# Closing the first phase's blocks beside the second phase's tiles, and loading the down weights later

## The chip, the cores and the metric

The kernel runs on one core of one Trainium2 chip. The metric is device time in microseconds (us) of that core, the median of the timed runs.

Engines are named as in the profile: PE (TensorE, matrix products), PEld (its weight loads), DVE (VectorE), ACT (ScalarE), POOL (GpSimd), SP (SyncE, which only issues transfers here). SBUF is the on-chip memory, PSUM holds the results of products.

## The reference

The input `x` is 4 x 1024 rows of 128 channels, 4096 tokens, here 32 blocks of 128. Two layers stand one behind the other, each with a layernorm ahead of it, a layernorm behind it and a residual sum:

```python
x = x + _layernorm(attn(_layernorm(x), weight))      # 16 heads, softmax over 1024 rows
x = x + _layernorm(ffn(_layernorm(x), ...))
```

The second is a mixture of experts. A block `h = x + layernorm(x) @ attn_w.T` comes first, then for each token `t` (the normalised row of `h`):

```python
logits = t @ gate_w.T                                # 8 experts
top_vals, top_idx = top_k(logits, 2)
rw = softmax(top_vals)                               # weights of the two choices
for e in range(8):
    oe = (silu(t @ gate_proj[e].T) * (t @ up_proj[e].T)) @ down_proj[e].T
    out = out + comb[:, e:e+1] * oe                  # comb: rw where e was chosen, else 0
return h + out
```

All is float32; the inner width of an expert is 512.

## The kernel before

**Attention** takes the first 1040 us of the span: 16 iterations (`ITERS`) of two head pairs, written for all engines by hand with semaphores. Beside the later ones, finished blocks go through the residual sum, the layernorms and the logits, and the routing of the first phase is worked out (`route_first` on DVE, in iterations 13 to 15; a copy of the ranks on ACT in `row_work`, L1115).

**Two phases of expert tiles.** Routing sorts the two choices of each token by expert and cuts them into tiles of 128 rows. The first phase holds blocks 0 to 13 (`SPLIT` = 14), the second blocks 14 to 31. An expert's last tile may be partly empty, so there are 2n + 7 tiles for n blocks: 35 and 43, together 78 (`NTILE`). The second phase is routed beside the tiles of the first (`route_second`).

**One tile** takes these steps. POOL gathers its 128 rows from HBM (`rows<-zn_dram`, L761). PE transposes them (L1057). ACT writes them twice (L1204, rows_t and rows_hi) and DVE makes their low part (L1743, rows_lo). PE forms gate and up with six products of 512 columns (L1047), ACT takes silu (L1192), DVE multiplies (L1727, inner). PE transposes that (L1018), ACT copies it (L1197), PE applies the down weights (L1027), DVE copies the result out (L1734, y_sb), and POOL scatters it to HBM by the row of its choice (`back_dram<-y_sb`, L765).

**Order.** Each engine runs its own list of steps: `each_tile` calls `step` for j from -4 to 79, and in step j an engine does its part of tile j + 4 (transpose), j + 3 (rows_lo), j + 2 (gate/up), j + 1 (inner), j (inner's transposes) and j - 1 (down, y). Steps up to 35 (`STATIC_STEPS` = 36) are written out; steps 36 to 71 are a loop of four steps a round on PE, ACT and DVE; the rest is written out again. PE reads the experts of its tiles from a packed list, once a step in the written-out part and once in four in the loop (L1010). POOL's steps are all written out: in step j it gathers tile j + 4 and scatters tile j - 4.

**Beside the tiles.** DVE has side rows at steps -4 to 12 (`side_rows`): the last eight blocks of attention, in two halves of four (blocks 24 to 27 and 28 to 31), go through residual sums (`residual`), `moments` (mean and variance) and `normalise`. The inverse root of a variance is formed by POOL (`root`, two instructions, L609 and L611); `ROOT_BEFORE_STEP` says ahead of which of POOL's steps. In a step DVE does inner, y, the side rows, and rows_lo last. Steps 15 to 30 hold the routing of the second phase; chunks of its one-hot lists (`hot_chunk`) are made at steps 22 to 27.

**Weights.** SP loads the split gate and up weights (`gu_hi`, `gu_lo`, six transfers) and the down weights (`down_sb`, 2 MB, L551) as buffers come free at the end of attention; the first gate/up product waits for all seven on one semaphore (L1043).

**The tail.** When every scatter has landed (L577), SP loads the rows of both choices for all 32 blocks (`back`), in six groups (`END`: 4, 4, 6, 6, 8 and 4 blocks). DVE forms the weights of the two choices (L1747 to L1751, with an Exp on ACT, L1213). For each group ACT scales the first choice (L1219), DVE adds the second one scaled (L1759) and then the first (L1763) and takes moments; POOL forms the root; ACT normalises (L1229), POOL adds to x_sb (L775) and SP stores. The last group is normalised and added by DVE itself (L1768, L1769).

## Time and profile before

| | |
|---|---|
| median of 3 runs | 1335.45 us (1335.4 to 1335.67) |
| the profiled execution | 1336.58 us |
| its span, first to last instruction | 1334.8 us |
| PE busy | 1246.4 us (93%) |
| DVE busy | 1113.4 us (83%) |
| ACT busy | 1114.0 us (83%) |
| POOL busy | 347.4 us (26%) |
| mean granted clock of PE | 0.981 |

A share of the span is a mean over stages with different limits. Times in the profile count from the first instruction. The granted clock is given as a share of 2.4 GHz; 0.5 is 1.2 GHz. Issues of transfers are shown with the engine that makes them (SPq is SP's queue).

### The profile page before, as it was taken

The page shows a single profiled execution, that of the slowest core. Times are in us where ns is not written, and L with a number is a line of the kernel's source. Part 1 is how long each engine was busy: PE and PEld are TensorE (multiplying, and loading weights), DVE is VectorE, ACT ScalarE, POOL GpSimd, SP SyncE. Part 2 cuts the span into 40 slices and gives each one's busy share as a digit, 9 for nine tenths or more (in the row PEclk, how much of TensorE's full clock was granted, in tenths as well). Part 3 has the DMA queues.
Part 4 walks back from the last instruction along what each step waited for, and adds up shares of the span by engine and source line. Part 5 has one row for each costly group of instructions (what it writes and reads, how often), then busy time and mean ns, then how long its engine had stood idle before and what let it go on. Part 6 is the DMA issues. An engine that isn't in the chain of part 4 may idle for free.

```text
span 1334.8 us, 22376 instructions
## 1 busy us (share of the span) xinstructions
PE 1246.4 (93%) x6901; PEld 969.8 (73%) x6902; DVE 1113.4 (83%) x2063; ACT 1114.0 (83%) x1033; POOL 347.4 (26%) x391
## 2 busy tenths in 40 slices
PE   2799999999999999999999999999999799999960
PEld 1577777777777777777777777777777688888850
DVE  6888888889999999999999989899999766744448
ACT  4899999999999999999999999999998466666645
POOL 6500000000111111211202021000036477676735
PEclk9999999999999999999999999999999899999985
DMA  7422211222222315241323342121215321111124
GB/s 179 151 42 39 34 31 31 63 64 40 56 58 54 76 40 119 73 100 26 88 45 70 77 100 51 32 38 31 50 19 194 142 65 48 39 52 46 46 76 138
DMA packets 53988, 90.88 MB, mean 68 GB/s; under 512 B 12768, under 2 KB 33376, under 8 KB 52768
## 3 DMA queue, kind: packets, MB, share of 16 engines
q1 hardware_dynamic: 48928, 79.80, 25.9%
q0 software_dynamic: 4992, 10.23, 2.7%
q8 instruction: 35, 0.57, 0.2%
q14 instruction: 33, 0.27, 0.1%
HBM read 34.54 MB, written 20.84 MB: 41 GB/s over the span
## 4 chain that ended last, share of the span: by engine, by line
PE 90%; DVE 5%; DMA 1%; issue 1%; POOL 1%; ACT 1%; SPq 0%; DVEq 0%; ACTq 0%
PE ps_acc L829 39%; PE ps_acc L836 17%; PE ps_acc L850 9%; PE ps_s L805 8%; PE ps_s L1047 8%; PE ps_acc L1027 5%; PE ps_acc L1018 3%; DVE acc L1256 1%; DVE e_hi L1564 1%; PE ps_acc L871 1%; PE ps_acc L1057 1%; DVE stats L1246 1%; PE ps_acc L885 1%; DMA back<-back_dram 0%; DVE e_lo L1576 0%
## 5 line engine op out<-in xcount | busy, mean ns | idle before, releaser
L1576 DVE TENSOR_TENSOR e_lo<-e_full,e_hi 128x2048 fp32r<-128x2048 f32 x256 | 592.9, 2316 | 60.0 <-ACT e_hi L1150 55.7
L1142 ACT ACTIVATE e_full<-ps_s 128x2048 f32<-128x2048 f32 x256 | 481.9, 1882 | 70.3 <-PE ps_s L805 57.7
L829 PE MATMUL ps_acc<-e_hi,val_hi 128*128 128x512 f32 x1024 | 430.9, 421 | 0.0
L829 PE MATMUL ps_acc<-e_hi,val_lo 128*128 128x512 f32 x1024 | 403.0, 394 | 0.0
L1150 ACT ACTIVATE e_hi<-e_full 128x1536 fp32r<-128x1536 f32 x256 | 381.1, 1489 | 8.5
L836 PE MATMUL ps_acc<-e_lo,val_hi 128*128 128x512 f32 x1024 | 274.8, 390 | 0.0
L829 PEld LDWEIGHTS ps_acc<-e_hi,val_hi 128*128 128x128 f32 x1024 | 192.6, 188 | 91.6 <-issue 55.8
L836 PEld LDWEIGHTS ps_acc<-e_lo,val_hi 128*128 128x128 f32 x1024 | 192.8, 188 | 41.7
L829 PEld LDWEIGHTS ps_acc<-e_hi,val_lo 128*128 128x128 f32 x1024 | 193.3, 189 | 33.4
L1305 DVE SCALAR_TENSOR_TENSOR acc<-ps_acc,z_inv,acc 128x128 f32<-128x128 f32 (+1 forms) x512 | 143.9, 343 | 2.3
L850 PEld LDWEIGHTS ps_acc<-w_all,ctx_t 128*128 128x128 f32 x1024 | 133.6, 191 | 11.7 <-issue 1.6
L805 PE MATMUL ps_s<-stack_r,stack_l 32*128 32x512 f32 x1024 | 130.4, 499 | 12.4 <-ACT e_full L1142 10.0
L676 POOL TENSOR_TENSOR var_res<-mv_res,eps_rows 128x2 f32<-128x2 f32 x24 | 5.0, 209 | 525.4 <-DVE mv_res L1320 525.4
L1564 DVE CAST e_hi<-e_full 128x512 fp32r<-128x512 f32 x256 | 117.9, 461 | 26.3 <-ACT e_full L1142 14.6
L850 PE MATMUL ps_acc<-w_all,ctx_t 128*128 (+1 forms) x1024 | 134.5, 274 | 1.2 <-ACT ctx_t L1100 1.2
L1727 DVE TENSOR_TENSOR inner<-silu_g,ps_s 128x512 f32<-128x512 f32 x78 | 53.5, 686 | 71.2 <-ACT silu_g L1192 71.1
L1192 ACT ACTIVATE silu_g<-ps_s 128x512 f32<-128x512 f32 x78 | 46.6, 597 | 78.8 <-PE ps_s L1047 78.5
L805 PEld LDWEIGHTS ps_s<-stack_r,stack_l 32*128 32x128 f32 x1024 | 49.3, 183 | 74.5 <-issue 47.2
L765 POOL DMA_INDIRECT back_dram<-y_sb,row_of x78 | 80.4, 1031 | 43.0 <-DVE y_sb L1734 29.7
L761 POOL DMA_INDIRECT rows<-zn_dram,token_of x78 | 77.1, 988 | 29.8 <-issue 21.8
L1027 PE MATMUL ps_acc<-down_sb,inner_t 128*128 x624 | 82.8, 276 | 0.7 <-DVE y_sb L1734 0.7
L1027 PEld LDWEIGHTS ps_acc<-down_sb,inner_t 128*128 128x128 f32 x624 | 75.8, 192 | 1.0 <-issue 1.0
(202 smaller groups left out, 1167.9 us busy)
## 6 DMA issues: line engine op xcount, KB each, us to landing
stack_l<-xt SPq DMA_DIRECT2D x256, 64.0 KB, 2.4
stack_r<-xt SPq DMA_DIRECT2D x256, 64.0 KB, 2.4
gu_chunk<-gu_w SPq DMA_DIRECT2D x16, 256.0 KB, 3.6
gu_dram<-gu_chunk_hi SPq DMA_DIRECT2D x16, 256.0 KB, 2.9
gu_dram<-gu_chunk_lo SPq DMA_DIRECT2D x16, 256.0 KB, 3.2
gu_hi<-gu_dram SPq DMA_DIRECT2D x4, 1024.0 KB, 4.9
gu_lo<-gu_dram SPq DMA_DIRECT2D x2, 2048.0 KB, 7.4
val_hi<-xn_dram SPq DMA_DIRECT2D x6, 512.0 KB, 3.6
```

The costliest lines, as they stand in the source:

```text
L765: pool.indirect_dma_start(back_dram[int(n >= TILES[0])][:], bass.IndirectOffsetOnAxis(row_of[:, n:n + 1], 0), y_sb[n % UNROLL], None).then ...
L805: last = pe.matmul(ps_s[:, u, :], stack_l[par][32 * u:32 * u + 32, s * P:(s + 1) * P], stack_r[par][32 * u:32 * u + 32, half * HALF:(half ...
L829: pe.matmul(ps_acc[half][:, head, :], v[par][:, s, :], e_hi[k % RING][:, u, :], start=(i == 0 and head not in begun), stop=False)
L836: last = pe.matmul(ps_acc[half][:, head, :], val_hi[par][:, s, :], e_lo[k % RING][:, u, :], start=False, stop=(i == 3 and u >= 2))
L850: last = pe.matmul(ps_acc[half][:, head, n * P:(n + 1) * P], ctx_t[:, head, half, n * P:(n + 1) * P], head_weights(it, par, head), start=T ...
L1027: last = pe.matmul(ps_y, inner_t[s % 2][:, n * P:(n + 1) * P], down_sb[:, bass.ds(down_e, 1), n, :].rearrange("p a c -> p (a c)"), start=( ...
L1047: last = pe.matmul(ps_gu[s % 2][:, part, :], row[s], w[:, bass.ds(gu_e, 1), cols].rearrange("p a f -> p (a f)"), start=(n == 0), stop=(n = ...
L1142: act.activation(e_full[:, k % 2], ps_s[:], ACT.Exp, scale=SCALE).then_inc(exp_done, 1)
L1150: act.activation(e_hi[k % RING][:, 0:ACT_UNITS, :], e_full[:, k % 2, 0:ACT_UNITS, :], ACT.Copy).then_inc(hi_act, 1)
L1305: ins = dve.scalar_tensor_tensor(rows_sum, ps[:, head, n * P:(n + 1) * P], z_inv[:, head, half * 4 + n:half * 4 + n + 1], rows_sum, ALU.mu ...
L1564: dve.tensor_copy(hi[:, ACT_UNITS:, :], full[:, ACT_UNITS:, :]).then_inc(hi_dve, 1)
L1576: dve.tensor_tensor(lo[:], full, hi[:], ALU.subtract).then_inc(split_done, 1)
```

## The change

1. **Down weights.** They get a semaphore of their own (`down_loaded`). SP issues their load when the first gather has landed; the first gate/up product waits for the six other transfers only, and the first down product for the down weights.
2. **The head's order on DVE.** In steps below 0, rows_lo is made ahead of the side rows. The side rows of steps -4 to -1 move: the last rows of the second half to step -3, the residual sum of the first half to -2, moments of the first half to -1 (with the residual sum of the second half, which was there), the sum with mix_sb to 0.
3. **Tiles written out.** `STATIC_STEPS` = `NTILE + 2`: no loop is left on PE, ACT and DVE, and PE reads the packed experts in each step.
4. **The first phase's 14 blocks are closed beside the second phase's tiles.** Their choices' weights begin in attention (a difference on DVE, an Exp on ACT) and are done at step 42. SP loads their rows (`back_first`, two transfers of 14 blocks) when the first 35 tiles' scatters have landed. From step 43 on, seven pairs of blocks take four steps each on DVE; POOL forms the root of a pair ahead of the gather of its step 46, 50, ... 70; SP stores each pair.
5. **The tail** closes the other 18 blocks, in groups of 4, 4, 6 and 4 (`END`); `back` moves to the place of gu_hi. The difference of the second phase's choices is formed at step 31.

```diff
-END = tuple(slice(n, m) for n, m in zip((0, 4, 8, SPLIT, 20, 28), (4, 8, SPLIT, 20, 28, NT)))
+END = tuple(slice(n, m) for n, m in zip((SPLIT, 18, 22, 28), (18, 22, 28, NT)))
+PAIRS = SPLIT // 2
+END_ROOT = LAST_ROOT + PAIRS
+CLOSE_AT = 43
-STATIC_STEPS = 36
+STATIC_STEPS = NTILE + 2
-NWEIGHTS = 7
+NWEIGHTS = 6
...
             def load_down(experts):
-                sp.dma_start(down_sb[:, experts], down_w[:, experts]).then_inc(weights_loaded, 16)
+                sp.dma_start(down_sb[:, experts], down_w[:, experts]).then_inc(down_loaded, 16)
...
             sp.wait_ge(pv_done, 8 * NPAIR - 2)
+            sp.wait_ge(rows_loaded[0], 16)
             load_down(slice(0, 8))
...
+            for u in range(UNROLL):
+                sp.wait_ge(y_stored[u], 16 * len(range(u, TILES[0], UNROLL)))
+            for k in range(TOPK):
+                sp.dma_start(back_first[k][:], back_dram[0][k * SPLIT * P:(k + 1) * SPLIT * P, :].rearrange("(n p) c -> p n c", p=P)
+                             ).then_inc(first_back_loaded, 16)
+            for q in range(PAIRS):
+                sp.wait_ge(first_out_ready, q + 1)
+                sp.dma_start(out[2 * q * P:(2 * q + 2) * P, :].rearrange("(n p) c -> p n c", p=P), x_sb[:, 2 * q:2 * q + 2, :]
+                             ).then_inc(out_stored, 16)
...
+                if (q := (j - CLOSE_AT - 3) // 4) in range(PAIRS) and j == CLOSE_AT + 4 * q + 3:
+                    root(slice(2 * q, 2 * q + 2), LAST_ROOT + q)
                 if (n := j + LOOK) < NTILE:
...
-                if u == 0 or isinstance(it, int):
+                if u == 0 or j == SECOND_PACK:
...
                     if isinstance(j, int) and j == 0:
                         pe.wait_ge(head_added, 4 * NPAIR)
+                        pe.wait_ge(down_loaded, 16)
...
                         act.activation(ranks_sb[:], ps_ranks[0], ACT.Copy).then_inc(ranks_copied, 1)
+                        act.wait_ge(gap_ready, 1)
+                        act.activation(comb[1][:, BLOCKS[0]], tmp[:, BLOCKS[0]], ACT.Exp).then_inc(gap_exp, 1)
...
+            def weigh_choices(i):
+
+                n = BLOCKS[i]
+                dve.wait_ge(gap_exp, i + 1)
+                done(dve.tensor_scalar(comb[0][:, n], comb[1][:, n], 1.0, None, ALU.add))
+                done(dve.reciprocal(comb[0][:, n], comb[0][:, n]))
+                dve.tensor_tensor(comb[1][:, n], comb[1][:, n], comb[0][:, n], ALU.mult).then_inc(comb_ready, 1)
+                dve.wait_ge(comb_ready, i + 1)
+
+            def close_pair(q, stage):
+
+                pair = slice(2 * q, 2 * q + 2)
+                if stage == 0:
+                    dve.wait_ge(first_back_loaded, 16 * TOPK)
+                    for k in range(TOPK):
+                        for n in range(pair.start, pair.stop):
+                            ins = dve.scalar_tensor_tensor(acc[:, n, :], back_first[k][:, n, :], comb[k][:, n:n + 1], acc[:, n, :],
+                                                           ALU.mult, ALU.add)
+                        done(ins)
+                if stage == 1:
+                    moments(acc, pair)
+                if stage == 3:
+                    done(normalise(in_acc, acc, pair, LAST_ROOT + q))
+                    dve.tensor_tensor(x_sb[:, pair, :], x_sb[:, pair, :], acc[:, pair, :], ALU.add).then_inc(first_out_ready, 1)
+
+            def close_first(j):
+
+                if j == CLOSE_AT - 1:
+                    weigh_choices(0)
+                if CLOSE_AT <= j < CLOSE_AT + 4 * PAIRS:
+                    close_pair((j - CLOSE_AT) // 4, (j - CLOSE_AT) % 4)
...
-                if j == -4:
+                if j == -3:
                     last_rows(second_half)
-                if j == -3:
+                if j == -2:
                     residual(first_half, 0)
-                if j == -2:
+                if j == -1:
                     moments(x_sb, first_half)
-                    dve.wait_ge(mix_copied, NITEM - 1)
-                    done(dve.tensor_tensor(acc[:, TAIL_GATE:TAIL_MIX, :], acc[:, TAIL_GATE:TAIL_MIX, :], mix_sb[:], ALU.add))
-                if j == -1:
                     residual(second_half, 1)
                 if j == 0:
                     moments(x_sb, second_half)
+                    dve.wait_ge(mix_copied, NITEM - 1)
+                    done(dve.tensor_tensor(acc[:, TAIL_GATE:TAIL_MIX, :], acc[:, TAIL_GATE:TAIL_MIX, :], mix_sb[:], ALU.add))
...
+                now = step_no(it, u)
+                if now is not None and now < 0:
+                    split_rows()
+                if now is not None:
                     side_rows(now)
                     route_second(now)
+                    close_first(now)
+                if now is None or now >= 0:
+                    split_rows()
```

## Rows read from the trace of the kernel before

**Rows 1.** The chain that ended last, shares of the span by engine.

```profile
PE 90%; DVE 5%; DMA 1%; issue 1%; POOL 1%; ACT 1%; SPq 0%; DVEq 0%; ACTq 0%
```

**Rows 2.** Busy time by stretches, after the line that names the columns.

```profile
core 0: us, PE busy (x) PEld busy (x) DVE busy (x) ACT busy (x) POOL busy (x), PEclk, DMA share, GB/s
1045.60:1061.49 15.89, 12.28 (x50) 9.29 (x51) 12.71 (x49) 6.95 (x16) 7.34 (x10) 0.68 0.05 14
1115.56:1118.38 2.82, 2.82 (x20) 2.52 (x19) 2.40 (x7) 1.84 (x6) 2.21 (x3) 1.00 0.15 47
1134.31:1149.74 15.43, 15.43 (x126) 13.85 (x125) 13.69 (x32) 10.95 (x25) 11.10 (x9) 1.00 0.22 44
1155.64:1169.76 14.12, 14.12 (x96) 12.60 (x95) 6.99 (x18) 9.21 (x22) 10.77 (x12) 1.00 0.15 48
1172.76:1276.49 103.73, 103.25 (x685) 90.47 (x684) 45.45 (x108) 66.15 (x146) 72.72 (x74) 1.00 0.17 47
```

**Rows 3.** Timeline of the head: start us, us, engine, line, [idle before <-releaser].

```profile
1033.57 0.43 SPq L551 DMA_DIRECT2D down_sb<-down_w  x1
...
1040.28 1.25 POOL L761 DMA_INDIRECT rows<-zn_dram,token_of  x1 [0.80 <-issue]
...
1047.09 0.45 PE L1057 MATMUL ps_acc<-ident,rows 128*128 128x128 f32 x1 [4.08 <-issue]
...
1049.90 0.79 PE L1047 MATMUL ps_s<-gu_hi,rows_hi 128*128 x1 [0.93 <-DVE rows_lo L1743]
...
1061.20 0.29 DVE L1743 TENSOR_TENSOR rows_lo<-rows_t,rows_hi 128x128 fp32r<-128x128 f32 x1
```

**Rows 4.** Timeline of the tail, DVE and then POOL.

```profile
1297.99 1.14 DVE L1759 SCALAR_TENSOR_TENSOR acc<-back,comb,acc 128x128 f32<-128x128 f32 x4 [5.25 <-DMA back<-back_dram]
...
1305.11 1.66 DVE L1759 SCALAR_TENSOR_TENSOR acc<-back,comb,acc 128x128 f32<-128x128 f32 x6
...
1309.57 1.66 DVE L1759 SCALAR_TENSOR_TENSOR acc<-back,comb,acc 128x128 f32<-128x128 f32 x6
...
1320.73 1.13 DVE L1759 SCALAR_TENSOR_TENSOR acc<-back,comb,acc 128x128 f32<-128x128 f32 x4
...
1325.92 4.70 DVE L1256 TENSOR_SCALAR acc<-acc,mv,rstd 128x128 f32<-128x128 f32 x4 [1.27 <-POOL rstd L611]
1330.66 0.69 DVE L1769 TENSOR_TENSOR x_sb<-x_sb,acc 128x512 f32<-128x512 f32 x1
...
1325.86 1.80 POOL L775 TENSOR_TENSOR x_sb<-x_sb,acc 128x768 f32<-128x768 f32 x1
1327.95 2.34 POOL L775 TENSOR_TENSOR x_sb<-x_sb,acc 128x1024 f32<-128x1024 f32 x1 [0.29 <-ACT acc L1229]
```

**Rows 5.** DMA: GB/s in 40 slices of 1020 to 1062; gathers of 1150 to 1290.

```profile
GB/s 8 16 0 0 0 101 218 421 476 172 437 421 453 421 375 421 374 437 468 437 374 468 437 258 78 8 0 0 0 62 0 0 62 0 0 0 0 0 0 55
...
rows<-zn_dram,token_of POOLq DMA_INDIRECT x43, 2.5
```

**Rows 6.** Timeline of POOL in the tiles, and two transposes on PE.

```profile
1066.58 1.13 POOL L761 DMA_INDIRECT rows<-zn_dram,token_of  x1 [0.19 <-issue]
...
1069.05 0.20 POOL L609 TENSOR_TENSOR var<-mv,eps_rows 128x2 f32<-128x2 f32 x1
1069.33 0.71 POOL L611 TENSOR_TENSOR rstd<-var,minus_half 128x2 f32<-128x2 f32 x1
...
1069.67 0.14 PEld L1057 LDWEIGHTS ps_acc<-ident,rows 128*128 128x128 f32 x1 [0.43 <-DMA rows<-zn_dram,token_of]
...
1134.88 1.44 POOL L765 DMA_INDIRECT back_dram<-y_sb,row_of  x1 [0.90 <-DVE y_sb L1734]
...
1155.44 0.97 POOL L761 DMA_INDIRECT rows<-zn_dram,token_of  x1 [6.78 <-DVE row_of L1488]
1156.71 1.07 POOL L765 DMA_INDIRECT back_dram<-y_sb,row_of  x1 [0.30 <-issue]
...
1159.66 0.27 PE L1057 MATMUL ps_acc<-ident,rows 128*128 128x128 f32 x1
```

More of the change, by code:

```diff
@@ L215, in build @@
         down_sb = at(88 * K, "down_sb", [P, E, FB, C])
-        back = [at((104 + 16 * k) * K, f"back{k}", [P, NT, C]) for k in range(TOPK)]
+        back = [at((24 + 16 * k) * K, f"back{k}", [P, NT, C]) for k in range(TOPK)]
+        back_first = [at((10 + 7 * k) * K, f"back_first{k}", [P, SPLIT, C]) for k in range(TOPK)]
         silu_g, inner, inner_t = ([at((104 + 4 * k + 2 * i) * K, f"{name}{i}", [P, F])[:] for i in range(2)]
@@ L325, in build @@
         weights_loaded = sem("weights_loaded")
+        down_loaded = sem("down_loaded")
         gu_chunk_loaded = sem("gu_chunk_loaded")
@@ L383, in build @@
         bias_ready = sem("bias_ready")
+        first_back_loaded = sem("first_back_loaded")
+        first_out_ready = sem("first_out_ready")
         back_loaded = [sem(f"back_loaded{i}") for i in range(NEND)]
@@ L421, in each_tile @@
             for j in range(-LOOK, STATIC_STEPS):
-                step(j // UNROLL, j % UNROLL)
-            with eng.Fori(STATIC_STEPS // UNROLL, NTILE // UNROLL - 1) as it:
-                for u in range(UNROLL):
-                    step(it, u)
-            for j in range((NTILE // UNROLL - 1) * UNROLL, NTILE + 2):
                 step(j // UNROLL, j % UNROLL)
@@ L590, in _ @@
                 sp.dma_start(out[n.start * P:n.stop * P, :].rearrange("(n p) c -> p n c", p=P), x_sb[:, n, :]).then_inc(out_stored, 16)
-            sp.wait_ge(out_stored, 16 * NEND)
+            sp.wait_ge(out_stored, 16 * (PAIRS + NEND))
         @block.gpsimd
@@ L770, in _ @@
                 if i < NEND:
-                    root(END[i], LAST_ROOT + i)
+                    root(END[i], END_ROOT + i)
                 if i >= 2:
@@ L1008, in step @@
                     pe.wait_ge(pack_ready, 2)
-                if u == 0 or isinstance(it, int):
-                    packs[0] = pe.value_load(pack[int(j is None or j >= SECOND_PACK)][0:1, bass.ds(it + 1, 1)]).with_bounds(min_val=0, max_val=E ** PACKED - 1)
+                if u == 0 or j == SECOND_PACK:
+                    packs[0] = pe.value_load(pack[int(j >= SECOND_PACK)][0:1, bass.ds(it + 1, 1)]).with_bounds(min_val=0, max_val=E ** PACKED - 1)
                 down_e = pe.snap(expert_of(u, -1)) if down_tile else None
@@ L1209, in _ @@
             each_tile(act, step)
-            act.wait_ge(gap_ready, 1)
-            act.activation(comb[1][:], tmp[:], ACT.Exp).then_inc(gap_exp, 1)
+            act.wait_ge(gap_ready, 2)
+            act.activation(comb[1][:, BLOCKS[1]], tmp[:, BLOCKS[1]], ACT.Exp).then_inc(gap_exp, 1)
             def scale(i):
-                act.wait_ge(comb_ready, 1)
+                act.wait_ge(comb_ready, 2)
                 act.wait_ge(back_loaded[i], 16 * TOPK)
@@ L1501, in route_first @@
                     picked_sums(0, r - 10)
+                if r == 13:
+                    dve.tensor_tensor(tmp[:, BLOCKS[0]], top[1][:, BLOCKS[0]], top[0][:, BLOCKS[0]], ALU.subtract).then_inc(gap_ready, 1)
                 if r == 16:
@@ L1719, in route_second @@
                         make_pack(1, stage)
+                if j == LISTS_AT + 2:
+                    dve.tensor_tensor(tmp[:, BLOCKS[1]], top[1][:, BLOCKS[1]], top[0][:, BLOCKS[1]], ALU.subtract).then_inc(gap_ready, 1)
             def step(it, u):
@@ L1734, in step, with split_rows @@
                     dve.tensor_copy(y_sb[s], ps_y).then_inc(y_ready, 1)
-                if (now := step_no(it, u)) is not None:
+                def split_rows():
+                    if t := tile(it, u, LOOK - 1):
+                        i, s, j = t
+                        dve.wait_ge(rows_t_ready, 2 * j + 2)
+                        need(dve, gu_psum, j - UNROLL + 1)
+                        dve.tensor_tensor(rows_lo[s], rows_t[s], rows_hi[s], ALU.subtract).then_inc(rows_lo_ready, 1)
+                now = step_no(it, u)
+                if now is not None and now < 0:
+                    split_rows()
+                if now is not None:
                     side_rows(now)
                     route_second(now)
-                if t := tile(it, u, LOOK - 1):
-                    i, s, j = t
-                    dve.wait_ge(rows_t_ready, 2 * j + 2)
-                    need(dve, gu_psum, j - UNROLL + 1)
-                    dve.tensor_tensor(rows_lo[s], rows_t[s], rows_hi[s], ALU.subtract).then_inc(rows_lo_ready, 1)
-            each_tile(dve, step)
-            dve.tensor_tensor(tmp[:], top[1][:], top[0][:], ALU.subtract).then_inc(gap_ready, 1)
-            dve.wait_ge(gap_exp, 1)
-            done(dve.tensor_scalar(comb[0][:], comb[1][:], 1.0, None, ALU.add))
-            done(dve.reciprocal(comb[0][:], comb[0][:]))
-            dve.tensor_tensor(comb[1][:], comb[1][:], comb[0][:], ALU.mult).then_inc(comb_ready, 1)
-            dve.wait_ge(comb_ready, 1)
+                    close_first(now)
+                if now is None or now >= 0:
+                    split_rows()
+            each_tile(dve, step)
+            weigh_choices(1)
             for i in range(NEND + 1):
@@ L1765, in _ @@
                 if 1 <= i < NEND:
-                    negative_bias(END[i - 1], LAST_ROOT + i - 1)
+                    negative_bias(END[i - 1], END_ROOT + i - 1)
             n = END[-1]
-            done(normalise(in_acc, acc, n, LAST_ROOT + NEND - 1))
+            done(normalise(in_acc, acc, n, END_ROOT + NEND - 1))
             dve.tensor_tensor(x_sb[:, n, :], x_sb[:, n, :], acc[:, n, :], ALU.add).then_inc(last_out_ready, 1)
```

## The prediction

> **What bounds the kernel now.** I read the chain of waits first, then busy time by stretches, then each stretch in order of time. PE holds 90% of the chain [rows 1], nearly all of it in attention, which the change leaves alone but for two small operations. So I look at three places: the head of the expert tiles (about 1040 to 1061 us), the 78 tiles, and the tail behind the last of them.
>
> In the tiles PE is the bound: in the stretch of five tiles from 1155.64 it is busy for all 14.12 us, 2.824 a tile, and in the 36 tiles of the rolled loop for 103.25 of 103.73, while DVE is busy for 45.45, 1.26 a tile [rows 2]. In the head PE waits: its first transpose of gathered rows starts at 1047.09 after 4.08 us idle, though that gather was issued at 1040.28, and the first gate/up product starts at 1049.90 [rows 3]. In the tail PE is done, and DVE, POOL and ACT close 32 blocks; DVE works nearly without a break from 1297.99 to its last add at 1330.66 [rows 4], 3.5 us before the span ends.
>
> **The sum is made on the profiled execution**: span 1334.8, its own time 1336.58, and the median of the timed runs 1335.45. I take the differences found in the span from the median.
>
> **Tail.** END has four groups of 4, 4, 6 and 4 blocks in place of six with 32 blocks. The first three have sizes that stand in the rows: two of 4 from 1297.99 to 1305.11, 7.12 us, and one of 6 from 1305.11 to 1309.57, 4.46. The last of 4 begins at 1320.73 in before; its normalise begins at 1325.92 and waits at the end for POOL's root, 5.19 us in all. That gives 16.8 us from the first block landed to the last normalise, where before takes 27.9. The normalise of four blocks took 4.70 us: POOL adds 768 and then 1024 columns to x_sb beside it (1.80 and 2.34 us), and DVE ends 0.33 us after POOL [rows 4]. In the changed kernel 512 and 768 columns are left for POOL there, by these rows about 1.4 + 1.8 and the gap of 0.29 between them, so I take 3.8 us. The last add and the store behind it are the same. Gain 11.1 + 0.9 = 12.0 us. If POOL does not hold the normalise, it takes what four such operations take at the pace of the other DVE rows, 1.14 [rows 4], and the gain is 14.7; if it still takes 4.70, 11.1. Fewer bytes are read back, with the first group unchanged in size, so its landing stays; the earlier weights of choices stand beside the last scatter and gain nothing.
>
> **Loop.** The 36 steps of the rolled loop take 103.73 us; 36 at 2.824 are 101.7 [rows 2]. Written out, they gain 2.1 us. The straight steps hold one load of the packed experts each and run at 2.824 all the same. The rows give no gain beyond this and no loss; fetching more code could cost, and the stretch of straight code from 1155.64 with PE busy throughout says that it is hidden there.
>
> **Head.** Gate/up parts and down weights are issued in one row, down last, at 1033.57 [rows 3]; the engines move some 430 GB/s until about 1045 [rows 5]. The 2048 KB of down are 4.9 us of that, so without them the stream is through at about 1040.2, when the first gather is issued. A gather alone lands 2.5 us after its issue [rows 5], here at about 1043. PE is then ready with its transpose some 3.9 us earlier. DVE is next late: it adds the last heads until 1045.6, and from there to the end of the fifth tile's rows_lo at 1061.49 it is busy for 12.71 of 15.89 us [rows 2, 3]. The change puts rows_lo ahead of the side rows and moves those back by a step, but drops none of them, so at most 3.2 us can go from this stretch. A few handshakes stay: I take 2.5. From below, if DVE meets new waits on silu or on POOL's roots (each root moves with its moments), 0.5. The down weights, issued at about 1043.3, need their 4.9 us and the start, and land at about 1051. The first down product follows the first tile's gate/up at half the clock, silu, inner and transposes behind DVE's side rows, by my estimate at about 1055; each us that the weights come later than that is lost. Gathers 1 to 3 are beside this load and may land late by as much as the first does now, 4.3 us; tiles 2 and 3 wait for DVE anyway. SP holds nothing else behind its new wait but the tail's zn stores, due tens of us later.
>
> **Closing 14 blocks beside the tiles.** Per pair DVE has in four steps: four scaled adds (1.14 us for four [rows 4]), two moments, nothing, and a normalise and an add. The heaviest step is 1.26 + 1.14 = 2.40 us of DVE. The step from 1115.56 has DVE busy for just 2.40 and PE for all of 2.82 [rows 2]: hidden. The steps of one-hot chunks have DVE busy for 13.69 us in five and take 15.43, 3.09 each: if the scaled adds act like these, 0.27 x 7 = 1.9 us.
>
> POOL is tighter. A tile costs it a gather and a scatter, 72.72 / 74 = 0.98 us each in the loop [rows 2], and a gap of 0.30 behind each [rows 6], 2.57 of the 2.82. A root of two adds 0.20 + 0.71 and its gaps, 1.2 us, and takes the place of one gap of 0.3: 4 x 2.57 + 0.9 = 11.2 a pair, against 4 x 2.82 = 11.3. It keeps up, barely. Its root is placed two steps behind the moments. So was the root ahead of tile 8's gather, issued at 1066.58: PE waited 0.43 for that one [rows 6], with a root of six blocks. Two blocks are shorter in moments and root, so I expect no wait; 0.43 x 7 = 3.0 bounds it. Scatters beside one-hot work took 1.44 [rows 6] instead of 0.98; if two operations a pair stretch so, POOL needs 12.1, and 0.8 x 7 = 5.6 us come up, less the lead that it has, above 1 us. I take 0.7 for all of this, with bounds of 0 and 4.5.
>
> SP loads the first phase's rows back (1.8 MB) once tile 34's scatter has landed. The gathers then under way may be late by up to 4.3 us as in the head. Tile 35's gather landed 1.8 us ahead of its transpose at 1159.66 [rows 6], and POOL gains 0.25 a tile, so 4.0 us nine tiles on: nothing to 0.3, taken as nothing. Seven stores of 128 KB are as small as two gathers each. On SP the loads of the tail stand behind the seven pairs; the last of these is due at step 70, eight steps ahead of the last tile's copy of y. In attention one Exp on ACT and one subtract on DVE are new, 0.2 us each by the nearest small row [rows 6], beside PE's products: nothing, or 0.4 if not.
>
> **Sum:** 12.0 + 2.1 + 2.5 - 0.7 = 15.9 us less: 1335.45 - 15.9 = 1319.5 us.
>
> **Rivals.** First, POOL becomes the bound of the second phase. For it: 11.2 of 11.3, and the 1.44. Against: the lead, and DVE's work here is lighter than one-hot chunks. Costs 4.5 instead of 0.7: 1323.3.
> Beside it stands a rule of the Trainium skill ("SBUF — State Buffer", section "Who interferes with whom"): DVE and GpSimd share one port pair, which one of them holds for a whole instruction while the other stops, and a normalise of DVE's kind can hold it. The trace agrees at the tail, with the 4.70 us normalise; in the tiles the rule would have each pair's normalise hold up POOL's gathers, which is this rival's time.
>
> Second, the tail gives more: POOL's adds come late or early enough to leave the normalise alone, 14.7 instead of 12.0, and DVE loses all 3.2 in the head. Against: root, adds and normalise follow each other as before. 1335.45 - 14.7 - 2.1 - 3.2 + 0.7 = 1316.2.
>
> Third, the head gains nothing: the first gather still lands behind gate/up parts, or the side rows that stand one step later make DVE as late as now. For it: the stream's end at 1040.2 is an estimate, right at the issue, and DVE is the bound anyway. 1335.45 - 12.0 - 2.1 + 0.7 = 1322.0.
>
> Fourth, slower: closing makes PE wait once a pair, and each wait brings its clock down. In the stretch from 1045.60 the mean clock is 0.68, so 10.2 of 15.89 us at 1.2 GHz (half), after the idle of 4.08; in the tiles' stretches it is 1.00, 2.4 GHz [rows 2]. If the gather behind each root left PE idle like that, seven stretches of 10.2 us at half the clock would cost 5.1 each, 35.7 in all: 1354. From the fourth on the gain of 16.6 is gone. Against: the wait of 0.43 at 1069.67 is the nearest case to a pair's root, a tenth of that idle.
>
> **Chances.** Forecast 0.62, first rival 0.13, second 0.10, third 0.11, fourth 0.03, and 0.01 that gain and loss cancel. The range takes in the first three: 1315.0 to 1324.5. What a measurement of this kernel can tell from no change is about 0.2%, 2.7 us: faster 0.96, same 0.01, slower 0.03.
>
> **What would show it.** Right: the first transpose at about 1043 with no more than 1 us idle; y copies 2.82 us apart through what was the loop, and in the steps of closing too; no DVE wait on first-phase rows; some 21 us from the first END group's scaled adds to the last add. Wrong: PE waiting on gathers every fourth tile, POOL without idle through the second phase, a normalise over 4 us at the end, or a granted clock under 1.00 among the tiles.

## The result and the profile after

The changed kernel takes 1317.96 us, the median of four runs (1317.7 to 1318.25), against 1335.43 us (1335.27 to 1335.67) for the kernel before beside it: 17.5 us less, a ratio of 0.9868 with a 95% interval of 0.9856 to 0.988. The forecast was 1319.5, in a range of 1315.0 to 1324.5. The profiled execution has a span of 1316.2 us, 18.6 less than before's; before's was 1.1 us above the median of its runs, so most of the difference between 18.6 and 17.5 lies in which execution was profiled.

Where the 18.6 us went is read off the copies of y, DVE's `y_sb<-ps_acc` rows. Each column is the time from one mark to the next in the two profiled executions.

| stretch | before | after | less |
|---|---|---|---|
| start to the copy of y of tile 0 | 1059.85 | 1057.77 | 2.1 |
| tile 0 to tile 34 | 109.91 | 109.20 | 0.7 |
| tile 34 to tile 71 | 106.73 | 104.88 | 1.85 |
| tile 71 to the last tile | 14.77 | 14.73 | 0.0 |
| last copy of y to the end | 43.58 | 29.67 | 13.9 |

First, busy time by stretches in the kernel after, which answers [rows 2]: the same part of the head, five tiles at the same time (now tiles 30 to 35, before 29 to 34), the stretch that was the rolled loop (tile 35 to 71), the one step in it that is longer, and the five behind that.

```profile
core 0: us, PE busy (x) PEld busy (x) DVE busy (x) ACT busy (x) POOL busy (x), PEclk, DMA share, GB/s
1045.60:1061.49 15.89, 12.43 (x61) 10.15 (x62) 13.94 (x55) 6.98 (x15) 8.16 (x10) 0.89 0.33 128
1155.64:1169.76 14.12, 14.12 (x97) 12.61 (x96) 6.44 (x16) 9.21 (x22) 10.76 (x12) 1.00 0.16 51
1169.80:1271.85 102.05, 101.82 (x685) 90.64 (x684) 64.17 (x188) 66.34 (x146) 76.86 (x86) 1.00 0.28 75
1181.08:1184.36 3.28, 3.05 (x20) 2.44 (x19) 1.27 (x3) 1.90 (x6) 2.67 (x3) 1.00 0.84 233
1184.36:1198.47 14.11, 14.11 (x96) 12.60 (x95) 8.54 (x26) 9.21 (x22) 8.73 (x11) 1.00 0.15 40
```

The 36 steps take 102.05 us instead of 103.73, with PE busy for all but 0.23 of it, though DVE has 64.17 us of work there instead of 45.45. The exception is the fourth line: 3.28 us, with the DMA engines busy for 0.84 of it.

The head after, on SP, POOL, PE and DVE, answers [rows 3]:

```profile
1042.98 0.33 SPq L553 DMA_DIRECT2D down_sb<-down_w  x1
...
1040.23 1.25 POOL L777 DMA_INDIRECT rows<-zn_dram,token_of  x1 [0.80 <-issue]
...
1042.96 0.33 PE L1074 MATMUL ps_acc<-ident,rows 128*128 128x128 f32 x1
...
1046.07 0.49 PE L1064 MATMUL ps_s<-gu_hi,rows_hi 128*128 x1 [1.49 <-DVE rows_lo L1795]
...
1050.28 0.33 PE L1074 MATMUL ps_acc<-ident,rows 128*128 128x128 f32 x1 [2.56 <-DMA rows<-zn_dram,token_of]
...
1051.48 0.29 DVE L1795 TENSOR_TENSOR rows_lo<-rows_t,rows_hi 128x128 fp32r<-128x128 f32 x1 [1.09 <-ACT rows_hi L1223]
```

The first transpose has lost its idle time of 4.08 us and starts 4.1 us earlier, the first gate/up product 3.8 earlier. Then comes a wait that before did not have: the gathers of tiles 2 and 3, issued at 1043.04 and 1044.29, land 7.19 and 7.38 us later, when the down weights are nearly through. PE stands for 2.56 us, and DVE for 1.09 behind it.

The tail after, DVE and then POOL, answers [rows 4]:

```profile
1293.43 1.14 DVE L1816 SCALAR_TENSOR_TENSOR acc<-back,comb,acc 128x128 f32<-128x128 f32 x4 [5.96 <-DMA back<-back_dram]
...
1296.72 1.10 DVE L1816 SCALAR_TENSOR_TENSOR acc<-back,comb,acc 128x128 f32<-128x128 f32 x4
...
1304.29 1.13 DVE L1816 SCALAR_TENSOR_TENSOR acc<-back,comb,acc 128x128 f32<-128x128 f32 x4
...
1308.88 3.56 DVE L1275 TENSOR_SCALAR acc<-acc,mv,rstd 128x128 f32<-128x128 f32 x4 [1.36 <-POOL rstd L625]
1312.47 0.69 DVE L1826 TENSOR_TENSOR x_sb<-x_sb,acc 128x512 f32<-128x512 f32 x1
...
1308.81 3.03 POOL L791 TENSOR_TENSOR x_sb<-x_sb,acc 128x512 f32<-128x512 f32 x2
```

From the first scaled add to the last normalise it takes 15.45 us where before took 27.93. The last normalise still runs beside POOL's adds and takes 3.56 us.

### The profile page after: what moved, and what is told of

It reads as the page before. It is cut to its first block, busy times and chain, and to the rows that moved or that the text cites. A ratio compares the mean times of both kernels' runs of the same rounds, so it can differ in the third digit from the quotient of the medians.

```text
span 1316.2 us, 22098 instructions
## 1 busy us (share of the span) xinstructions
PE 1242.2 (94%) x6901; PEld 968.8 (74%) x6901; DVE 1118.8 (85%) x2098; ACT 1104.4 (84%) x1006; POOL 345.1 (26%) x399
## 4 chain that ended last, share of the span: by engine, by line
PE 85%; DVE 6%; issue 2%; DMA 2%; POOL 1%; ACT 1%; SPq 0%; DVEq 0%; ACTq 0%
PE ps_acc L845 37%; PE ps_acc L852 17%; PE ps_acc L866 8%; PE ps_s L821 8%; PE ps_s L1064 6%; PE ps_acc L1044 5%; PE ps_acc L1034 2%; DMA rows<-zn_dram,token_of 1%; DVE e_lo L1597 1%; DVE e_hi L1585 1%; DVE acc L1275 1%; PE ps_acc L887 1%; PE ps_acc L1074 1%; DVE stats L1265 1%; ACT e_full L1161 1%
## 5 line engine op out<-in xcount | busy, mean ns | idle before, releaser
L821 PE MATMUL ps_s<-stack_r,stack_l 32*128 32x512 f32 x1024 | 130.4, 499 | 12.9 <-ACT e_full L1161 10.4
```

Of the source, the lines that this page charges most:

```text
L821: last = pe.matmul(ps_s[:, u, :], stack_l[par][32 * u:32 * u + 32, s * P:(s + 1) * P], stack_r[par][32 * u:32 * u + 32, half * HALF:(half ...
```

## Experiments

All medians stand here together. The kernel before had a median of 1335.4 to 1335.9 us in each group of runs; "first y" and "tile 35 to 71" are from the profiled execution.

| run | edit | median, us (runs) | first y | tile 35 to 71 |
|---|---|---|---|---|
| changed kernel, first | | 1317.96 (1317.7 to 1318.25) | 1057.77 | 102.05 |
| e5 | the same again | 1317.82 (1316.45 to 1318.55) | 1057.76 | 102.1 |
| e3 | before, loop written out | 1332.66 (1332.43 to 1332.99) | 1059.64 | 101.60 |
| e6 | before, down weights later | 1335.72 (1335.23 to 1336.35) | 1059.79 | 103.8 |
| e1 | down weights at the old place | 1319.45 (1318.63 to 1320.02) | 1058.44 | 102.0 |
| e2 | down weights behind the 4th gather | 1317.91 (1317.16 to 1318.98) | 1057.04 | 102.0 |
| e12 | an experts' load in each step | 1319.13 (1317.72 to 1319.26) | 1058.54 | 102.4 |
| e4 | rows back in seven pairs | 1317.52 (1317.33 to 1318.64) | 1057.82 | 101.60 |
| e9 | no closing beside the tiles | 1317.57 (1317.26 to 1319.14) | 1057.63 | 101.60 |
| e10 | a second power for each pair | 1322.54 (1321.94 to 1322.97) | 1057.76 | 106.67 |
| e7 | tail's adds moved | 1316.99 (1315.5 to 1317.21) | 1057.93 | 101.95 |
| e8 | e2, e4 and e7 joined | 1317.17 (1315.61 to 1320.35) | 1057.13 | 101.6 |
| e11 | best | 1315.87 (1315.18 to 1316.1) | 1057.23 | 101.60 |

**e5, the same kernel again.**

> The changed kernel as it stands, again, beside the three kernels below. It should give 1318.0 us as before, and its spread tells what the comparisons with it can carry: if single runs lie as far apart as 1317.2 to 1319.0, the head's landings differ from run to run, and differences under some 0.7 us between variants are read from the traces and not from the medians.

The same median, and single runs 2.1 us apart, where the first four lay 0.6 apart. So an edit's price under about 1 us is taken from the traces below.

**e3, the loop alone.** The kernel before with its `Fori` replaced by the straight loop, and with the load of the packed experts kept to one step in four, as the changed kernel has it:

```
-STATIC_STEPS = 36
+STATIC_STEPS = NTILE + 2
...
-            with eng.Fori(STATIC_STEPS // UNROLL, NTILE // UNROLL - 1) as it:
...
-                if u == 0 or isinstance(it, int):
+                if u == 0 or j == SECOND_PACK:
```

Point 3 of the change says that PE reads the packed experts in each step; its diff, like this one, has it read them in one step of four.

> The kernel before with one edit: the rolled loop of 36 steps is written out, everything else stays. Theory (the rolled loop costs 2.1 us by its 103.73 us against 36 x 2.824): 1333.3 us, steps of 2.82 us throughout. Rival (straight code pays as much elsewhere, in fetching it, and the loop's cost is hidden): 1335.2 to 1335.6.

It measured 2.9 us less. The stretch of the loop:

```profile
1171.75:1273.36 101.61, 101.61 (x685) 90.72 (x685) 45.81 (x109) 66.37 (x146) 72.61 (x74) 1.00 0.19 50
```

PE has no idle time left, and the loop accounts for 103.73 - 101.61 = 2.1 us. With the step into the loop (tile 34 to 35: 3.00 us in before, 2.82 here) it is 2.3. A further 0.43 lies at one straight step, tile 17 to 18: 4.13 us in before and in e6, 3.69 to 3.74 in the written-out kernels but e12. The loop's theory holds, and its term was too small by what that step gave. A further 0.2 us is at the first copy of y.

**e12, the load of the packed experts.** In the changed kernel, `if u == 0 or j == SECOND_PACK:` ahead of the load on PE becomes `if True:`.

> The changed kernel with the load of the packed experts on PE put back into every step (before had one in each straight step; the change left one in four). Theory (step 17 to 18 took 4.13 us in before and 3.69 after because PE's load stands open behind its wait for the window sums): the copies of y of tiles 17 and 18 lie 4.1 us apart again, the other steps stay at their length (2.82 us where they had it), and the time is 0.4 us more, about 1318.3 us. Rival (that step is shorter for another reason, such as the fetching of code around the loop): it stays at 3.7 us and the time at 1317.8 us. Second rival (the rolled loop's 0.25 us for each four steps came from these loads and not from the loop's end): the steps from tile 35 on grow by 0.06 us or more, and the time is 1320 us.

Tile 17 to 18 took 3.96 us and not 4.1, so the loads make about 0.27 of the 0.43, and the other 0.16 stays open. The steps from tile 40 on keep 2.82 us: what the loop lost, about 0.25 us for each four steps, came from the loop itself and not from these loads. The median of 1319.13 is more than the first theory gave; the trace has 0.8 us of that in the head (below, on the clock) and 0.36 at the step of tile 39, which waits behind the rows' load (3.64 us against 3.28).

**e6, the down weights alone.** The kernel before with the one wait ahead of the down weights, and PE's first down product waiting for them:

```
             sp.wait_ge(pv_done, 8 * NPAIR - 2)
+            sp.wait_ge(rows_loaded[0], 16)
             load_down(slice(0, 8))
```

> The kernel before with one edit: the down weights are issued when the first gather has landed; the side rows keep their old order, the loop and the tail stay. Theory (both parts of the head are needed: in the old order rows_lo stands behind 3.7 us of side rows on DVE and begins at 1049.4 us however early the gather lands): the first transpose moves to about 1043 us, the first gate/up product stays near 1049.8, the first copy of y within 0.3 us of before, time 1335.2 to 1335.8; worse by up to 1 us if the late gathers of tiles 2 and 3 meet PE. Rival (the earlier gather alone gives the head's gain): first copy of y 2.1 us earlier, 1333.4 us.

```profile
1044.59 0.30 PE L1060 MATMUL ps_acc<-ident,rows 128*128 128x128 f32 x1 [1.62 <-issue]
...
1049.87 0.79 PE L1050 MATMUL ps_s<-gu_hi,rows_hi 128*128 x1 [3.54 <-DVE rows_lo L1746]
...
1049.34 0.29 DVE L1746 TENSOR_TENSOR rows_lo<-rows_t,rows_hi 128x128 fp32r<-128x128 f32 x1
```

The first transpose is 2.5 us earlier than in [rows 3], and nothing comes of it, as the theory said, though the gather landed at 1044.49 and not at 1043: PE's wait of 4.08 us ahead of the transpose is now one of 3.54 us ahead of the product, because rows_lo stands behind 3.7 us of side rows on DVE. 1335.72 against 1335.87 us for before in the same group: no gain.

**e1, the new order of side rows without the later down weights.** The changed kernel without that one wait.

> The changed kernel with one line taken out: SP no longer waits for the first gather, so the down weights are issued behind the gate/up parts as before; the new order of side rows stays. Theory (the head's gain comes from the first gather landing 3.9 us earlier): the first transpose goes back to about 1047 us and the first copy of y comes some 2.1 us later, so 1320.1 us or a little more (up to 1320.8, if the 2.8 us that had been gained by tile 18 all hang on it). Rival (DVE is the bound of the head, and rows_lo ahead of the side rows made the gain): under 0.5 us later, 1318.0 to 1318.5.

```profile
1047.33 0.29 DVE L1794 TENSOR_TENSOR rows_lo<-rows_t,rows_hi 128x128 fp32r<-128x128 f32 x1 [1.75 <-ACT rows_hi L1222]
...
1058.44 0.28 DVE L1787 COPY y_sb<-ps_acc 128x128 f32<-128x128 f32 x1
```

Neither theory in full. The first gather lands at 1046.01 and DVE now waits for it, but the first copy of y is still 1.4 us earlier than before's 1059.85 (1.2 earlier than e3's, which has the old order too). The earlier gather adds 0.7 us to that in the trace; this is what is left of it after the late gathers of tiles 2 and 3 (e2). In the medians it adds 1.6 beside e5, and e1's profiled execution was the fastest of its four. So in the profiled executions the new head without the later transfer gives two thirds of the 2.1 us at the first y; by the medians the gather's part is larger. With e6, the transfers matter only once the order is changed.

**e2, the down weights later still.** `rows_loaded[0]` becomes `rows_loaded[3]`.

> The changed kernel with the down weights issued when the fourth gather (tile 3) has landed, not the first. Theory (gathers of tiles 2 and 3 queue behind the down weights and PE and DVE wait for them): they land 2.5 to 3 us after their issue, near 1046 and 1047; DVE's wait of 1.09 us ahead of tile 2's rows_lo goes, the first copy of y comes 1.1 us earlier, and the time is about 1316.9 us; the down weights land near 1053, ahead of the first down product. Rival (tiles 2 and 3 wait for DVE anyway, as the prediction had it): 1317.7 to 1318.2. Second rival (all of PE's 2.56 us comes back): 1315.4.

```profile
1050.55 0.28 DVE L1795 TENSOR_TENSOR rows_lo<-rows_t,rows_hi 128x128 fp32r<-128x128 f32 x1
...
1057.04 0.29 DVE L1788 COPY y_sb<-ps_acc 128x128 f32<-128x128 f32 x1
```

Gathers 2 and 3 land 2.49 us after their issue, DVE's wait of 1.09 us is gone, and the first copy of y is 0.73 us earlier: so tiles 2 and 3 did not "wait for DVE anyway". e8, with the same edit, has its first y at 1057.13, and the six profiles with the changed kernel's own head (the first, e5, e4, e9, e10 and e7) at 1057.63 to 1057.93. The median does not show it (1317.91), though 0.6 us of it is left at tile 34's copy. Something is given back: tile 4's gather now queues behind the down weights (landed after 5.71 us, with its transpose 0.04 us behind), and this execution's first gather landed 1.2 us later than the changed kernel's. I take 0.7 us from the trace as the price of the late gathers at the first y, and leave open how much of it single runs keep.

**e4, the first phase's rows in seven pairs.**

```
+            for q in range(PAIRS):
+                if q:
+                    sp.wait_ge(first_back_loaded, 16 * TOPK * q)
...
-                    dve.wait_ge(first_back_loaded, 16 * TOPK)
+                    dve.wait_ge(first_back_loaded, 16 * TOPK * (q + 1))
```

> The changed kernel with the first phase's rows loaded back in seven pairs of blocks, one pair behind the other, in place of two loads of 0.9 MB at once. Theory (the one long step, tile 39 to 40 in 3.28 us, comes from tile 44's gather queued behind these loads and landing after 6.8 us): that step takes 2.82 us and the time is 0.46 us less, about 1317.5 us. Rival (smaller loads beside more gathers delay more of them, or POOL sets the pace there anyway): 1318.0 us or later, with other steps over 2.9 us.

The transfers' rows of the stretch from 1170 to 1200 us, first of the changed kernel with the wait in question behind them, and then of this one (KB each, median us to landing):

```profile
back_first<-back_dram SPq DMA_DIRECT2D x2, 896.0 KB, 7.3
rows<-zn_dram,token_of POOLq DMA_INDIRECT x10, 2.6
...
1182.66 0.33 PE L1074 MATMUL ps_acc<-ident,rows 128*128 128x128 f32 x1 [0.23 <-DMA rows<-zn_dram,token_of]
```

```profile
back_first<-back_dram SPq DMA_DIRECT2D x14, 128.0 KB, 2.4
rows<-zn_dram,token_of POOLq DMA_INDIRECT x10, 2.8
```

In the changed kernel tile 44's gather, issued at 1175.82, 1.4 us behind the two loads, landed after 6.80 us, and PE waited for it in the step of 3.28 us. In pairs, it landed after 2.49 us and the step takes 2.82. The 36 steps take 101.60, as in e3. The theory holds. The edit does two things at once, smaller loads and each pair issued only when the one before has landed; which of the two it needs is not tested.

**e9, no closing beside the tiles.** Load, scaled adds, moments, roots, normalises and adds of the first 14 blocks are gone; a small copy on DVE sets off each store.

> The changed kernel without the work of closing the first phase's 14 blocks beside the tiles: their load back, scaled adds, moments, roots, normalises and adds are left out; the seven stores stay where they are, behind a small copy on DVE. This leaves part of the computation out, to price what closing costs beside the tiles. The prediction's term: 0.7 us less (bounds 0 and 4.5), 1317.2 us. Theory (the one step that waits behind the load is the whole cost): 0.46 us less, 1317.4 us, and every step from tile 35 to 71 takes 2.82 us. Rival (POOL without room costs more in most executions than in the profiled one, and makes single runs lie 2 us apart): 1316.5 us or less, and the single runs lie within 0.7 us of each other as those of the kernel with the loop alone written out do.

The 36 steps take 101.60 us, exactly what e4 takes with all of this work in place:

```profile
1169.69:1271.29 101.60, 101.60 (x685) 90.71 (x684) 46.94 (x119) 66.36 (x146) 72.58 (x74) 1.00 0.22 59
```

So 17 us of DVE's work and 4 of POOL's cost nothing beside PE, and the load's one wait of 0.46 us is the whole price of closing in the tiles. The rival is not borne out: the median is no lower than the theory's, and single runs lie 1.9 us apart without the closing too.

**e10, POOL's room.** Behind each pair's root one more power into an unused buffer:

```
                     root(slice(2 * q, 2 * q + 2), LAST_ROOT + q)
+                    pool.tensor_tensor(row_rstd["res"][:], var[:, 2 * q:2 * q + 2], minus_half[:, 0:RB], ALU.pow)
```

> The changed kernel with one operation added on POOL for each pair: the power of the root is taken a second time, into an unused buffer, so that POOL has about 0.85 us more to do in each 11.30 us. Theory (POOL has no room left: by the trace its operations of one pair with their gaps fill 11.29 of 11.30 us): it falls behind by 0.85 us a pair, 5.9 us in seven; the gathers land 2.2 us ahead of their transposes behind the first root, which takes up part, so PE waits some 3 to 4 us in all, and the time is 1321 to 1322 us. Rival (the gaps of 0.30 us in front of POOL's transfers are slack that gives way): 1317.8 to 1318.3 us and steps of 2.82 us.

One round of POOL in the changed kernel, root and gather to root and gather, and then the same place here:

```profile
1206.35 1.02 POOL L777 DMA_INDIRECT rows<-zn_dram,token_of  x1 [0.20 <-issue]
...
1216.46 0.19 POOL L623 TENSOR_TENSOR var<-mv,eps_rows 128x2 f32<-128x2 f32 x1
1216.73 0.72 POOL L625 TENSOR_TENSOR rstd<-var,minus_half 128x2 f32<-128x2 f32 x1
1217.64 1.01 POOL L777 DMA_INDIRECT rows<-zn_dram,token_of  x1 [0.19 <-issue]
```

```profile
1219.72 1.02 POOL L778 DMA_INDIRECT rows<-zn_dram,token_of  x1 [0.18 <-PE ps_acc L1075]
...
1230.93 0.69 POOL L770 TENSOR_TENSOR rstd_res<-var,minus_half 128x2 f32<-128x2 f32 x1
1231.80 1.02 POOL L778 DMA_INDIRECT rows<-zn_dram,token_of  x1 [0.18 <-issue]
```

A round takes 11.29 us there and 12.08 here, against PE's 4 x 2.824 = 11.30. The added 0.69 us comes up in full, with 0.1 besides, and the kernel is 4.7 us slower than in e5, 0.5 above what the theory gave: POOL has no room left. In the changed kernel it just fits.

**e7, the tail's adds.** POOL adds groups 0 and 1 ahead of the next root; DVE adds group 2 behind its last normalise.

```
-                if i < NEND:
-                    root(END[i], END_ROOT + i)
-                if i >= 2:
+                if 2 <= i < NEND:
...
+                if i < NEND:
+                    root(END[i], END_ROOT + i)
...
             done(normalise(in_acc, acc, n, END_ROOT + NEND - 1))
+            n = END[-2]
+            dve.wait_ge(norm_done, 2 + NEND + 1)
+            dve.tensor_tensor(x_sb[:, n, :], x_sb[:, n, :], acc[:, n, :], ALU.add).then_inc(first_out_ready, 1)
```

> The changed kernel with the adds to x_sb of the tail in another place: POOL adds groups 0 and 1 ahead of the roots of groups 2 and 3, and DVE itself adds group 2 behind the last normalise. No POOL operation is left beside the last normalise. Theory (POOL's adds hold DVE's normalise: 3.56 us for four, against 1.1 for the same four elsewhere): it takes 1.1 to 1.3 us, DVE's added 0.96 us stands behind it, and the kernel is 1.5 us shorter, 1316.5 us. Rival (the normalise is held by ACT's work beside it, or by something that stays): it takes over 3 us still and the added operation costs its 0.96 us, 1318.9 us.

```profile
1309.19 1.11 DVE L1277 TENSOR_SCALAR acc<-acc,mv,rstd 128x128 f32<-128x128 f32 x4 [1.36 <-POOL rstd L627]
1310.38 0.96 DVE L1830 TENSOR_TENSOR x_sb<-x_sb,acc 128x768 f32<-128x768 f32 x1
1311.25 0.69 DVE L1832 TENSOR_TENSOR x_sb<-x_sb,acc 128x512 f32<-128x512 f32 x1
```

The same four operations take 1.11 us instead of 3.56 with nothing of POOL's beside them, and ACT still at work: the theory holds. DVE is done 1.6 us earlier from the last copy of y on. Of that 1.2 reaches the end of the span: from the last add to there it takes 0.4 us longer, with two stores close together. The median is 0.8 below e5's, where the theory gave 1.5.

**e8 and e11, what can be had.** e8 joins e2, e4 and e7.

> Three edits joined: down weights behind the fourth gather, the first phase's rows loaded back in seven pairs, and the tail's adds taken from beside the last normalise. Theory: the gains add up, 0.4 (long step) and 1.5 (tail) and 0 to 0.8 (head), so 1315.2 to 1316.1 us. Rival (the edits disturb each other, for example the stores at the end queue behind one another): 1316.5 us or more.

Two of its single runs were at 1315.6 and two at 1318.7 and 1320.35, so its median, 1317.17, says little: two runs fit the theory and two lie beyond the rival's 1316.5. The profiled span, 1313.8 us, is what the parts add up to. e11 has the down weights wait for the second gather (`rows_loaded[1]`), since tile 3's rows were not expected to be needed before 1051 us, the edits of e4 and e7, and DVE adds epsilon for each pair.

> Meant to be faster than both kernels: the down weights behind the second gather (not the first, nor the fourth), the first phase's rows loaded back in seven pairs, the tail's adds taken from beside the last normalise, and of each pair's root the adding of epsilon done by DVE, so that POOL has 0.5 us less for each pair. Theory: 0.4 for the long step, 1.2 for the tail, 0.5 for the head (tile 2's gather lands in time, tile 3's lands near 1051.3 us, where its transpose stands), so a span near 1314 us and 1315.7 us of time. Rival (the head's gain is lost again, as DVE is its bound): 1316.4 us. If POOL's lack of room is what spreads single runs, they lie within 1 us here.

1315.87 us, a ratio to before of 0.985 (0.9834 to 0.9867): 19.8 us less than before and some 2 us less than the changed kernel, with single runs 0.9 us apart. It is the fastest kernel here by the median. Tile 3's rows landed at 1052.10 and PE stood 2.35 us for them, and still the first y is 0.5 us earlier than in the changed kernel. The narrow spread fits POOL's lack of room as its cause, but e9, where POOL has more room still, spread over 1.9 us, so that cause stays open.

## Why the prediction came out, point by point

**The sum came nearer than its terms.** It was made on the profiled spans, where it gave 15.9 us less and 18.6 came. Set off from before's median it is 1.5 us from the measured time, because before's profiled execution was 1.1 us slower than that median: so much of it is luck.

**Tail: the mechanism was right, its size too small, 12.0 us forecast and 13.6 measured from the first scaled add on.** The first three groups were taken at 7.12 + 4.46 = 11.58 us from [rows 4] and took 10.86. In before's profiled execution the second group waits 0.34 us for its load and then 0.29 for ACT. These two waits do not belong to the old tail: e6, whose tail is before's to the last line, has neither, and its first three groups take 10.85 us; e3's, also before's, take 11.14. So the 0.7 us come from which execution of before was profiled, not from the change, and 12.9 of the 13.6 are left to it. The last group was taken with before's own way to its root, 5.19 us, and took 4.59: in before POOL's add of 768 columns stands ahead of that root. These are the lines, of before (DVE, then POOL) and of e6:

```profile
1301.70 1.15 DVE L1759 SCALAR_TENSOR_TENSOR acc<-back,comb,acc 128x128 f32<-128x128 f32 x4 [0.34 <-DMA back<-back_dram]
...
1322.83 1.80 POOL L775 TENSOR_TENSOR x_sb<-x_sb,acc 128x768 f32<-128x768 f32 x1
1324.59 0.20 POOL L609 TENSOR_TENSOR var<-mv,eps_rows 128x4 f32<-128x4 f32 x1
```

```profile
1301.30 1.11 DVE L1762 SCALAR_TENSOR_TENSOR acc<-back,comb,acc 128x128 f32<-128x128 f32 x4
```

The normalise was taken at 3.8 and took 3.56, and e7 shows that POOL's adds are what holds it. The Trainium skill ("SBUF — State Buffer", section "Who interferes with whom") has DVE and GpSimd share a port pair which one instruction holds to its end; 3.56 us with POOL's adds and 1.11 without agree with it at this place. The last 0.3 us of the 13.9 are the ends: the landing is 0.1 later, the last store 0.4 shorter.

**Loop: right, and too small by one step.** 2.1 us forecast; the loop gave 2.3 (e3). The 1.85 of the table is this less the 0.46 that closing costs. The sentence that failed is "The straight steps hold one load of the packed experts each and run at 2.824 all the same". Behind a wait of PE for DVE, at tile 17, the load stands open, and one load for four steps takes 0.27 us off that step (e12), of 0.43 in all. What the 0.7 us up to tile 34 hold beyond that lies in the steps from tile 3 to 12, which move by as much from one execution to the next (tile 5 to 6: 4.40 us in the changed kernel, 5.30 in e7).

**Head: 2.5 us forecast and 2.1 measured at the first copy of y, but the way there was partly another.** The forecast began with the gather, 3.9 us earlier, and had DVE limit what comes of it. The gather came 4.1 us earlier. e6 shows that by itself this is worth nothing, and e1 that the rest of the new head gives 1.4 of the 2.1. That this is the order of the side rows alone is not shown, because the granted clock moves with it: the stretch from 1045.60 has a mean of 0.68 in before, e3 and e6, and of 0.89 in the changed kernel, e1 and e2. e12, which adds only loads on PE to the changed kernel, had 0.68 and its first y 0.8 us later, so up to 0.8 of the 2.1 us may be the clock's; no run here separates the two. The step that failed is "tiles 2 and 3 wait for DVE anyway". Their gathers were late by 4.7 and 4.9 us (7.19 and 7.38 against 2.5 in [rows 5]), a little over the 4.3 in the text; DVE waited 1.09 us for them, and 0.7 us of y hangs on it (e2). The down weights landed 8.9 us after their issue, near 1051.8, and the first down product was at 1055.99: 1051 and 1055 had been said.

**Closing: 0.7 us forecast, 0.46 measured, and from the part that was priced at nothing.** That the size came near is luck, as the 0.7 stood for DVE and POOL. DVE was hidden, as worked out. POOL was put at 11.2 of 11.3 us a pair and took 11.29, without idle beyond the gaps of 0.30 us from the first pair's root on, which the prediction had named as a sign of being wrong; e10 shows that this edge is real, and e9 that it cost nothing. The load back was taken at 0 to 0.3 us, from a lead of 4.0 us that tile 44's gather would have and a lateness of 4.3. Both came out: the gather landed after 6.80 us against 2.5, and in e4, where it landed after 2.49, it was 3.9 us ahead of its transpose. That leaves 0.4 us, and the step lost 0.46. What failed is "taken as nothing": a wait that the prediction's own numbers left was put at zero.

**The rivals.** POOL as the bound did not come, by a margin of 0.01 us in 11.30. POOL's gathers take 0.97 to 1.02 us throughout the closing. The rule of the shared port that stood beside this rival (the Trainium skill, "SBUF — State Buffer", section "Who interferes with whom") would have a pair's normalise hold up a gather beside it; this trace does not test that, as in each of the seven pairs the gather ends up to 0.02 us ahead of the normalise. In e10 one gather, from 1198.32, does lie beside a normalise, and takes 0.97 us. The tail did give more, but not by the mechanism named for it: POOL's adds still held the normalise. That the head gains nothing holds for the down weights alone (e6). The clock does not fall at the pairs: it is 1.00 in every stretch of the tiles.

## What to carry to other kernels

An engine that waits for a transfer may have a second wait of the same length right behind it: before moving the transfer, look at what the next engine in line is doing at that moment, since here the 4 us ahead of the first transpose were worth nothing until DVE's order was changed too. Each large load that is put beside small gathers has to be priced against their lead, at the one gather that has least of it; cut into pieces of 128 KB, each pair behind the one before, it cost nothing. Where an engine's work fills 11.29 of 11.30 us, nothing is lost, but the next 0.7 us is.

## What the runs showed of the hardware

**The place of the half clock in the head changes from one execution to the next.** PE's first gate/up operation in the head takes 0.49 us at the full 2.4 GHz and 0.79 at 1.2 GHz. In two executions of the same changed kernel (the first profile and e5) it fell on different tiles: in the first, tile 0's products ran at the full clock and the clock fell near 1051.4 us, in the middle of tile 1's; in e5 tile 0's ran at half and tile 1's at full. The mean of the stretch from 1045.60 was 0.89 in both and the first y came at the same time. In e12 both tiles and half of the third ran at half the clock:

```profile
1046.30 0.79 PE L1064 MATMUL ps_s<-gu_hi,rows_hi 128*128 x1 [1.44 <-DVE rows_lo L1795]
...
1051.02 0.79 PE L1064 MATMUL ps_s<-gu_hi,rows_hi 128*128 x1
...
1045.60:1061.49 15.89, 13.83 (x58) 10.77 (x59) 13.48 (x52) 6.86 (x16) 8.08 (x10) 0.68 0.33 130
```

There the stretch had 0.68, as in before, and the first y came 0.8 us later than in the changed kernel; e12's own edit, a load on PE in each step of the head too, may have a part in both. This may be what spreads the changed kernel's single runs over 2 us, where the loop alone written out (e3) keeps within 0.6; the runs without a profile show no clock by stretches, so that stays open. It was only seen here, not produced on purpose.

**A gather of 64 KB waits for most of a large load that is issued just ahead of it.** Gather 2 was issued 0.06 us behind the 2 MB of down weights and landed after 7.19 us; in e2, ahead of them, after 2.49. Behind two loads of 896 KB a gather took 6.80 us, among pieces of 128 KB 2.49. In the stretch from 1170 to 1200 us of the changed kernel the queues of these loads and of the gathers and scatters had (packets, MB, share):

```profile
q1 hardware_dynamic: 3616, 1.84, 23.2%
q0 software_dynamic: 658, 1.32, 15.3%
```

That is 0.5 KB a packet for the loads and 2 KB for the gathers. The Trainium skill ("DMA: Bandwidth & Descriptors", section "Queues, rings and completion order") has each DMA engine take turns between its queues, packet by packet; by that, as an estimate from these rows with their packets taken for the ones that alternate, the gather would lose less time to the load than its own bytes take, and not 4.3 us, so the measurement differs from it here. Why it waits is not shown.
